# Two attention stages as one program: the second stage's opening placed inside the first stage's last batch

### What is the reference?

```python
# B=16 batches, T=512 rows, C=256, H=16 heads of D=16, 1601 context keys, 8 experts, rank 16
q = proj(layernorm(x), Wq) / sqrt(D); k = proj(ctx, Wk); v = proj(ctx, Wv)
x = x + tanh(g_xattn) * (softmax(q @ k.T) @ v) @ Wo.T                # "cross"
xn = layernorm(x)                                                     # "expert"
h = relu(xn.mean(1) @ gw1.T + gb1); logits = h @ gw2.T + gb2
vals, idx = top_k(logits, 2); gates = softmax(vals)
# q, k, v and o each: y = t @ Wm.T + sum over the two experts of gates * U[idx] S[idx] V[idx] t + b
x = x + tanh(g_ffn) * o(softmax(q @ k.T) @ v)
```

### What does the change do?

The stages become one program with shared tiles. `stage_parts` returns, for each engine, the pieces of its stream, and one block calls them in turn. The 36 operations of the expert stage's opening and prologue are placed after given `PV` steps of the last cross batch (`MEET`: step number, then a letter for each operation); `place_all` gives those operations, and the ones of the last cross batch, the banks longest unused. The expert's weights are loaded during the cross stage, in part into tiles that the cross stage no longer needs (`cT`, and columns of `kst`). In the first cross batch VectorE does all five splits, SyncE's queue only writes parts and loads the later halves, and the first stack loads (groups 0 and 1) are issued on ScalarE's queue.

```diff
+MEET = """
+    2 t
+    10 X X H
+    11 l
+    14 g
+    15 c
+    20 w w
+    21 w
+    22 w
+    24 q
+    25 q
+    26 k
+    28 k
+    30 v
+    31 v
+    33 t
+    35 X X H
+    36 l
+    38 g c
+    40 x
+    41 x
+    42 x
+    43 x
+    44 x
+    45 x
+    46 x
+    47 x
+    49 r M
+    51 x x
+"""
...
+def meeting(cross, expert):
+
+
+
+    letter = {"t": "stats", "X": "xT", "H": "h", "l": "lg", "g": "gb", "c": "coef", "w": "W", "q": "Q", "k": "K",
+              "v": "V", "x": "max", "r": "MS", "M": "M"}
+    coming = [("opening", op) for op in [("stats",)] + expert.plans["opening"]]
+    coming += [("prologue", op) for op in expert.plans["prologue"]]
+    after = {int(line.split()[0]): line.split()[1:] for line in MEET.strip().splitlines()}
+    mine = [(kind, op) for kind in ("last", "tail") for op in cross.plans[kind]]
+    out, seen = [], 0
+    for kind, op in mine:
+        where = B - 1 if kind == "last" else kind
+        out.append((cross, where, cross.batch_of(where, op, where), op))
+        if op[0] == "PV" and (kind == "tail" or cross.turn[op] == 0):
+            for word in after.pop(op[1], []):
+                kind2, op2 = coming.pop(0)
+                assert op2[0] == letter[word], (op2, word)
+                batch = -2 if kind2 == "opening" else -1
+                out.append((expert, kind2, expert.batch_of(batch, op2, kind2), op2))
+    assert not coming and not after, (coming, after)
+    return out
...
+            def first_loads():
+
+
+                act.wait_ge(rows_set, 2)
+                act.wait_ge(first_out[0], FIRST * 16)
+                load_half(act, qst, qd, 0, 0, slice(0, T), first_q)
+                for c in range(NC):
+                    act.wait_ge(first_out[c + 1], FIRST * 16)
+                    load_half(act, kst, kd, 0, 0, slice(512 * c, 512 * c + CW[c]), first_k[c])
+                act.wait_ge(rows_set, 4)
+                load_half(act, qst, qd, 1, 0, slice(0, T), first_stacks)
+                load_half(act, kst, kd, 1, 0, slice(0, KEYS), first_stacks)
...
+            def prologue():
+
+                for c in range(-1, NC):
+                    write_first(c, range(FIRST), first_out[c + 1])
+                for c in range(-1, NC):
+                    write_first(c, range(FIRST, len(TERMS)), parts_out[(c + 1) % 2])
                 parts_in_dram(0)
...
+        @block.sync
+        def _(sp):
+
+            start, run, last_batch, rows_before_last, cross_residual, cross_last = c_sync(sp)
+            (small_weights, first_input, main_weights, low_rank_weights, second_input, first_parts, first_stacks,
+             run_experts, residual_rows, last_rows, all_stored) = e_sync(sp)
+            start()
+            small_weights()
+            run()
+            first_input()
+            main_weights()
+            last_batch()
+            second_input()
+            low_rank_weights()
+            first_parts()
+            rows_before_last()
+            cross_residual()
+            first_stacks()
+            cross_last()
+            sp.wait_ge(cross.signals["stored"], 16 * B)
+            run_experts()
+            residual_rows()
+            last_rows()
+            all_stored()
+
+        @block.tensor
+        def _(pe):
+
+            start, prologue, run, one, _ = c_tensor(pe)
+            start_experts, _, run_experts, expert_one, tail = e_tensor(pe)
+            start()
+            prologue()
+            run()
+            start_experts()
+            for st, where, b, op in met:
+                (one if st is cross else expert_one)(where, b, op)
+            run_experts()
+            tail()
+
+        @block.scalar
+        def _(act):
+
+            start, constants, prologue, run, one, _ = c_scalar(act)
+            start_experts, constants_experts, _, run_experts, expert_one, tail = e_scalar(act)
+            start()
+            start_experts()
+            constants()
+            prologue()
+            run()
+            for st, where, b, op in met:
+                if st is expert and op == ("Q", 0):
+                    constants_experts()
+                (one if st is cross else expert_one)(where, b, op)
+            run_experts()
+            tail()
+
+        @block.vector
+        def _(dve):
+
+            start, constants, prologue, run, one, _, _ = c_vector(dve)
+            _, constants_experts, _, run_experts, _, expert_one, tail = e_vector(dve)
+            start()
+            constants()
+            prologue()
+            run()
+            for st, where, b, op in met:
+                if st is expert and op == ("coef",) and where == "opening":
+                    constants_experts()
+                (one if st is cross else expert_one)(where, b, op)
+            run_experts()
+            tail()
+
+        @block.gpsimd
+        def _(pool):
+
+            constants, prologue, run, cross_residual, pack, cross_last = c_gpsimd(pool)
+            (constants_experts, layernorm, gate_exponential, scale_u, pack_experts, run_experts,
+             last_residual) = e_gpsimd(pool)
+            constants()
+            prologue()
+            constants_experts()
+            run()
+            pack(1)
+            layernorm(0)
+            cross_residual()
+            gate_exponential(0)
+            pack(2)
+            scale_u(0)
+            pack(3)
+            layernorm(1)
+            cross_last()
+            gate_exponential(1)
+            pack_experts()
+            scale_u(1)
+            run_experts()
+            last_residual()
```

More of the change, by code:

```diff
@@ L160, in __init__ @@
         self.splits = 4 + 4 * self.nc
-        self.by_dve, self.by_pool = ([-1, 0, 2], [1, 3]) if cross else ([-1, 0], [])
+        pieces = [len([c for c in range(-1, self.nc) if (c + 1) % 2 == i]) for i in range(2)]
+        self.writes = [len(TERMS) * n for n in pieces]
+        self.apart = [FIRST * n if cross else 0 for n in pieces]
         q, v = [("Q", 0), ("Q", 1)], [("V", i) for i in range(len(self.v_jobs))]
@@ L184, in __init__ @@
         self.jobs = Uses(self.plans, ("max", "OT", "O", "V", "lg", "W"))
-        self.place({op: banks for op, _, banks in here})
+        self.steady = {op: banks for op, _, banks in here}
+        self.banks, self.freed = {}, {}
     def first_maxima(self, v, opening):
@@ new lines, in place_all @@
+def place_all(cross, expert, met):
+    held = cross.place([None] * BANKS, ("opening", "prologue", "first", "mid", "nearly"), 0)
+    held = [h and (h[0], h[1] + h[0].base(B - 1), True) for h in held]
+    age = {k: k for k in range(BANKS)}
+    now = BANKS
+    for st, where, _, op in met:
+        kind = kind_of(where)
+        users = st.users(kind, op)
+        if not users:
+            continue
+        n = 2 if op[0] in ("max", "S") else 1
+        banks = sorted(age, key=age.get)[:n]
+        st.banks.setdefault(kind, {})[op] = banks
+        st.freed.setdefault(kind, {})[op] = [held[k] for k in banks]
+        for i, k in enumerate(banks):
+            held[k] = (users[0], users[0].at(where, op) + i, True)
+            now += 1
+            age[k] = now
+    held = [h if h[0] not in (expert.tiles, expert.jobs) else (h[0], h[1] - h[0].base(0), False) for h in held]
+    expert.place(held, ("first", "mid", "nearly", "last", "tail"), 0)
@@ L397, in run_stage @@
         first_k = [sem(f"first_k{c}") for c in range(NC)]
+        first_stacks = sem("first_stacks")
+        first_out = [sem(f"first_out{c + 1}") for c in range(-1, NC)]
         parts_out = [sem(f"parts_out{i}") for i in range(2)]
@@ L420, in run_stage @@
             wo_kept = sem("wo_kept")
+            late_loaded = sem("late_loaded")
         GATE_STEPS = 18
-        CONST_DVE, CONST_POOL = (8, 3) if cross else (9, 8 + EX)
-        block = ctx.enter_context(nc.Block())
+        CONST_DVE, CONST_POOL = (8, 3) if cross else (4, 5 + EX)
+        tiles.done, jobs.done = tile_done, ring_free
         x_rows = x_in.rearrange("b (p t) c -> b p t c", t=QT)
         out_rows = x_out.rearrange("b (p t) c -> b p t c", t=QT)
-        n_weights = 9 if cross else 16
+        n_weights = 9 if cross else 10
+        starts = lambda b: not cross and isinstance(b, int) and b == 0
         def over_batches(engine, body):
@@ L435, in over_batches @@
             body(B - 2)
-            body(B - 1)
+            if not cross:
+                body(B - 1)
         def flags(b):
@@ L446, in parts_written @@
             here = len([x for x in range(-1, c + 1) if (x + 1) % 2 == buffer])
-            per_batch = len([x for x in range(-1, NC) if (x + 1) % 2 == buffer])
-            return buffer, here * len(TERMS) * 16, per_batch * len(TERMS) * 16
+            return buffer, here * len(TERMS) * 16
         def first_parts(c):
@@ L455, in first_parts, with load_half @@
                 .rearrange("p (s c n) -> p s c n", s=3, c=CC)
+        qd, kd = stacks
+        def load_half(eng, stack, src, g, half, cols, done):
```

(152 more changed lines are left out.)

434 lines of the change are left out of this document (213 added, 221 removed).

### What did one profiled run look like?

The page is one execution under the profiler, slowest core; times in us unless marked ns, Lnnn a source line. Parts: engine busy times, 40 slices in busy tenths (PEclk is TensorE's granted clock), DMA queues, the critical chain, the costliest instruction groups (busy, mean ns, idle before and its releaser), DMA issues. The chain is left out here.

```text
span 3932.0 us, 93385 instructions
## 1 busy us (share of the span) xinstructions
PE 3743.8 (95%) x27456; PEld 1415.5 (36%) x27456; DVE 3223.8 (82%) x6133; ACT 2799.0 (71%) x5155; POOL 1049.6 (27%) x1427
## 2 busy tenths in 40 slices
PE   5999999999999999999999999998489999999998
PEld 2333333333333333333333333332234444444443
DVE  7888888888888888888888887885288888888885
ACT  1777777777777777777777776777257777777776
POOL 4312213121231312213122131200234343434340
PEclk7999999999999999999999999999689999999999
DMA  6343333433434334233433334310233333333331
GB/s 175 97 108 88 97 95 101 110 96 94 101 89 112 101 100 101 83 96 104 110 87 98 93 101 97 99 45 12 83 104 126 114 125 115 124 116 124 116 117 50
DMA packets 279889, 393.48 MB, mean 100 GB/s; under 512 B 50146, under 2 KB 201954, under 8 KB 279522
## 3 DMA queue, kind: packets, MB, share of 16 engines
q1 hardware_dynamic: 279522, 388.78, 36.0%
HBM read 217.72 MB, written 170.97 MB: 99 GB/s over the span
## 5 line engine op out<-in xcount | busy, mean ns | idle before, releaser
L1009 DVE TENSOR_REDUCE cross_mxp<-cross_bank 128x1 f32<-128x512 f32 (+1 forms) x3328 | 2002.8, 664 | 351.9 <-PE cross_bank L694 337.5
L875 ACT ACTIVATE cross_prob<-cross_bank 128x512 f32<-128x512 f32 (+1 forms) x3328 | 1727.4, 603 | 528.2 <-PE cross_bank L755 506.8
L755 PE MATMUL cross_bank<-cross_qst,cross_kst 64*128 64x512 bf16 (+1 forms) x6656 | 911.8, 380 | 10.7 <-ACT cross_prob L875 8.1
L818 PE MATMUL cross_heads<-cross_prob,cross_vp 128*32 128x512 f32 x6656 | 867.1, 605 | 0.6 <-ACT cross_prob L875 0.3
L1009 DVE TENSOR_REDUCE expert_mxp<-expert_bank 128x1 f32<-128x512 f32 x1024 | 634.8, 683 | 83.9 <-PE expert_bank L694 76.8
L694 PE MATMUL cross_bank<-cross_kst,cross_qst 64*128 64x512 bf16 (+1 forms) x4096 | 615.6, 338 | 60.8 <-DVE cross_mxp L1009 41.0
L875 ACT ACTIVATE expert_prob<-expert_bank 128x512 f32<-128x512 f32 x1024 | 528.0, 611 | 169.4 <-PE expert_bank L755 166.4
L1179 POOL COPY cross_vp<-cross_vs 128x208 f32<-128x208 f32 x256 | 82.2, 368 | 1640.4 <-DVE cross_vs L1027 1041.5
L694 PEld LDWEIGHTS cross_bank<-cross_kst,cross_qst 64*128 64x128 bf16 x4096 | 176.4, 94 | 798.1 <-DVE cross_mxp L1009 499.5
L755 PEld LDWEIGHTS cross_bank<-cross_qst,cross_kst 64*128 64x128 bf16 (+1 forms) x6656 | 292.7, 96 | 465.7 <-DVE cross_mxp L1009 166.9
L755 PE MATMUL expert_bank<-expert_qst,expert_kst 64*128 64x512 bf16 (+1 forms) x2048 | 280.4, 381 | 12.5 <-DVE expert_mxp L1009 5.0
(11 more groups left out here) (174 smaller groups left out, 3175.7 us busy)
## 6 DMA issues: line engine op xcount, KB each, us to landing
cross_k<-cross_parts SPq DMA_DIRECT2D x276, 256.0 KB
cross_kst<-cross_k SPq DMA_DIRECT2D x126, 400.2 KB, 6.5
cross_cT<-in_ctxT SPq DMA_DIRECT2D x16, 1601.0 KB, 8.6
cross_kst<-cross_k SPq DMA_DIRECT2D x128, 200.1 KB, 7.4
cross_q<-cross_parts SPq DMA_DIRECT2D x96, 256.0 KB
expert_q<-expert_parts SPq DMA_DIRECT2D x96, 256.0 KB
expert_k<-expert_parts SPq DMA_DIRECT2D x96, 256.0 KB
cross_qst<-cross_q SPq DMA_DIRECT2D x128, 128.0 KB, 3.9
```

Source lines behind the costliest of these rows:

```text
L755: mm = pe.matmul(psum[banks[e]][0:KR[kt], :], kst[r, g, hp, half, 128 * kt:128 * kt + KR[kt]], qst[r, g, hp, half, :], start=(half == 0), ...
L818: mm = pe.matmul(heads[32 * j:32 * j + 32, :], vp[g % 2][0:KR[kt], kt, VW * j:VW * j + 32], prob[s % NPROB][0:KR[kt], hp, e, :], start=(kt ...
L875: act.activation(prob[s % NPROB][0:KR[kt], hp, e, :], psum[banks[e]][0:KR[kt], :], ACT.Exp)\
L1009: dve.tensor_reduce(out, seen, AX.X, ALU.max).then_inc(ring_free, 1)
```

### How fast was the old version?

| what | value |
|---|---|
| median of three runs | 3936.12 us (3927.42 to 3939.21) |
| the profiled execution's own time | 3933.76 us |
| its span in the trace | 3932.0 us |
| TensorE busy | 3743.8 us (95%) |
| VectorE busy | 3223.8 us (82%) |
| ScalarE busy | 2799.0 us (71%) |
| GpSimd busy | 1049.6 us (27%) |
| mean granted TensorE clock | 0.978 of full speed |

### Faster or slower?

The edit saved 1.1% of the run time.

The changed kernel takes 3888.43 us (median of four runs, 3886.02 to 3892.26) against 3932.85 us before (four runs, 3927.42 to 3939.21): a ratio of 0.9891, interval 0.9878 to 0.9903, 44.4 us saved. The profiled execution spans 3884.3 us against 3932.0.

What follows compares the result with a forecast made beforehand. The prediction took the chain of waits to bound the kernel, with the seam wholly on it. Its terms, 84 - 20 - 4 + 3 = 63 us off 3936, gave 3873 us, range 3850 to 3902.

Steps and rivals of the forecast that it cites:

- What leaves the path at the seam: Between cross and expert stages: 80.8 us plus about 3 us for the last cross store leave the path, about 84 us.
- The work that moves: Into the last cross batch: some 28 us of TensorE and 35 us of VectorE work, expert scores included.
- What that work costs there: In the last cross batch: the moved work was charged 20 us, most of the TensorE work.
- short waits on ScalarE: In the last cross batch: TensorE's gaps were taken as these, the reason for charging most of its moved work.
- the strongest way to end slower: Last cross batch: expert steps stall cross scores; 13 us saved, 35 us lost, about 3958 us; chance of slower 0.03.
- The first cross batch: ScalarE waits for ten small expert loads, 4 us cost; group 1's stacks arrive sooner, the 2.7 us wait goes.

### Why was the prediction right in direction and too high in the gain?

Predicted were 3873 us (3850 to 3902), 63 us less than before; measured were 3888.43 us, 44.4 less. The main cause of the measured 44.4 us: the expert stage's opening and prologue left the seam, where they had stood alone on the path, and the stretch from the last cross store to the first expert store fell from 199.9 to 115.9 us, by 84.1 us. Against that the last cross batch, into which they went, grew from 222.9 to 268.7 us, by 45.9 us (measured from the store of batch 13's rows to that of batch 15's).

- What leaves the path at the seam: predicted 84 us, measured 84.1 us. Right. That it is the overlap, and not the merging into one program with early weight loads, was shown by putting all 36 expert operations behind the cross tail: the seam was then still 76.8 of 87.9 us, and the kernel took 3914.2 us: 14.8 us less than the kernel before on that chip, 25.8 us more than the change.
- The work that moves: predicted 28 us of TensorE and 35 us of VectorE, measured 31.6 and 36.8 us more busy time in the last cross batch. Near, but about 6 us of TensorE's part are matmuls slowed by the clock, as below; without them it is 25.6 us.
- What that work costs there: predicted 20 us, measured 45.9. This is the step that failed: it charged only most of the TensorE work, and nothing for new waits, since TensorE's gaps in that batch were "short waits on ScalarE". Three things were wrong in it. First, on balance no part of the work went into TensorE's gaps: with every matmul of the expert's corrected weights and projections in that batch issued twice, TensorE was busy 14.65 us more, the batch was 13.8 us longer, and its idle time stayed (36.7 and 36.1 us). Second, the gaps grew, by 13.4 us. In the kernel before, TensorE waited there 13.9 us for ScalarE and 8.6 us for VectorE, in the changed kernel 11.7 and 21.1 us. Every engine runs its list in order, and VectorE had the splits of the expert's queries and keys ahead of the cross maxima that free the score banks, so TensorE stood still for 5.4 and 4.4 us. Third, behind each pause the granted clock was 0.50 of full speed for 5 us, and 0.83 over a 20 us stretch. With these splits on GpSimd both pauses went, both stretches were at 1.00, the batch was 15.2 us shorter (8.0 us less idle, 6.0 us less busy) and the kernel took 3869.4 us. What the remaining 5.4 us of new idle time are was not tried. As the strongest way to end slower the prediction had named this blocking, every step of the expert's chain stalling the cross scores behind it, but all or nothing; it came in part. Of TensorE's two levels, 1.2 and 2.4 GHz, the scores show both: 1.03 us for four matmuls behind the pause, 0.59 before it. TensorE: Matmul & The Clock Gate, of the Trainium skill, has the same two levels in Part 1, and ties them to how busy TensorE has been; the trace agrees, with a granted clock of 1.00 up to the first pause and 0.50 behind it.
- The first cross batch: predicted 4 us of cost and 3 us of gain. The first projection came 2.0 us later than before (2.9 us in a second profile), since by the trace ScalarE waited for a small expert load, and a 2.7 us wait for a stack of queries and keys (group 1's) went. The first store came 1.2 us earlier, in the second profile 0.7 us later: near in size, and together about nothing.
- Not in the sum: the last cross batch also got the PSUM banks (the buffers that TensorE writes) longest unused. With the expert operations behind the cross tail, that batch took 214.2 us with these banks and 220.6 us with the fixed ones of the kernel before, in one trace each. So the growth of 45.9 us hides about 6 us of gain. And about 12 us of the gain lie outside the two stretches: 5.5 us in the first batch behind the cross loop, 6.2 us over the 15 other expert batches (65.4 instead of 65.7 us each for most). The first is in part a pause at the loop's exit, 2.26 us instead of 4.87; the second is unexplained. That the total missed by 19 us, and not by the 26 us of the failed step, is in part luck: no term of the prediction names these gains.

### What carries over to other kernels?

Moving work off an exposed seam into the neighbour's last batch paid the seam in full here, but the moved work of TensorE, busy 87% there, had to be paid in full too: its idle time was waits for other engines, not free room. Then look, for each moved operation, at what stands behind it in the same engine's list; an operation that waits for another engine, placed ahead of one that frees a buffer, turns its own wait into TensorE's. Such an operation can be better placed on an engine whose list nobody waits for at that point, even where it runs longer there: the splits took 1.7 times as long on GpSimd, and the kernel was 19.1 us faster.

### What did the runs show of the hardware that was not expected?

Two pauses of TensorE cost more than themselves here: they took 9.7 us, and without them the last cross batch was 15.2 us shorter, 6.0 us of it as slower matmuls behind the pauses, at a granted clock of 0.50 for 5 us each. And at the edge of a hardware loop TensorE paused with no wait that the profile shows:

```profile
2440.07 0.38 PE L796 MATMUL bank<-kst,qst 64*128 64x512 bf16 x2
2442.70 2.84 PE L887 MATMUL bank<-xT,wq 128*128 128x512 f32 x4 [2.26 <-issue]
```

Behind the cross loop's exit this was 2.26 us in both profiles of the changed kernel, 2.25 or 2.26 us in the four kernels derived from it, 4.87 us in the kernel before; with the expert operations behind the tail the trace also has 6.7 us at the loop's entry. What sets the length was not tried.
